# Flamingo block with two mixtures of experts: a three-bank ring in PSUM for the first attention, its denominators by DMA, and an earlier count of landed expert weights

### What does this kernel compute?

```python
dot = jnp.einsum('bhdt,bhds->bhts', q, k) / math.sqrt(HEAD_DIM)
mask = target_mask[:, :, :, None] * source_mask[:, :, None, :]
dot = mask * dot - (1.0 - mask) * NEG
amap = jax.nn.softmax(dot, axis=-1) * mask
out = jnp.einsum('bhts,bhds->bhdt', amap, v)
...
h = gelu(x @ we_gate[e]) * (x @ we_up[e])   # 8 experts, rows grouped by expert
y = h @ we_down[e]
```

### Which lines change?

Three things are changed in `attend`. First, `ps_m` gets a third bank and `ps_x` goes; the turned maxima take the place after the fourth maximum of a step and the picked numerators the place after the twelfth, so that a step uses 18 places of a ring of three (`place`, `bank`), and each writer waits for the reader of the place three before it (`bank_read`). Second, the fourth maximum of a block is issued behind `values`. Third, the denominators no longer pass through TensorE: SyncE writes the four rows of sums of each group to DRAM, reads the eight of a tile back as 128 x 32, VectorE inverts those 32 columns in one instruction at the end of even steps, and SyncE writes them out again and reads them back spread over 128 rows. The numerators are picked at the end of block 2 of odd steps, and multiplied after the first pair of reductions of block 3. In `experts_resident` SyncE counts expert e-2 as landed right after it has issued expert e.

```diff
@@ attend: shape of the ring, tiles @@
+    BANKS = 3
+    TURN_AT, PICK_AT = HC, 3 * HC + 1
+    def place(k):
+        return k + (k >= HC) + (k >= 3 * HC)
+    def bank(at):
+        return at % BANKS
+    def maximum_at(at):
+        return at - (at > TURN_AT) - (at > PICK_AT)
...
-        dsel = r.sb("dsel", [P, 2, P])
+        dens = r.sb("dens", [P, GH * 2 * T // P])
+        rdens = r.sb("rdens", [P, GH * 2 * T // P])
-        ps_m = r.ps("ps_m", [P, 2, 512])
+        ps_m = r.ps("ps_m", [P, BANKS, 512])
-        ps_x = r.ps("ps_x", [P, 512])
...
@@ GpSimd: dsel's memset and its two affine_selects are gone @@
@@ SyncE, step(j, g, u), between the mask's load and the loads of step j + 2 @@
+                if u % 2 == 1 and within(j, 5, NN + 4):
+                    i = 2 * g + u // 2 - 2
+                    sp.wait_ge(reciped, i + 1)
+                    if within(i, 1, NI):
+                        sp.sem_inc(apart, 1)
+                        sp.wait_ge(num_read, i)
+                    sp.dma_start(S["rden"].rearrange("h (a c) -> (h a) c", a=P // 8), rdens[:]).then_inc(rden_out, 16)
+                    sp.wait_ge(rden_out, 16 * i + 16)
+                    sp.dma_start(rden[:], S["rden"].unsqueeze(1).broadcast_to([8, HD, T])).then_inc(rden_in, 16)
+                if within(j, 3, NN + 3):
+                    c, q = (u - 3) % 4, (u - 3) % 2
+                    sp.wait_ge(o_copied, j - 2)
+                    sp.dma_start(S["den"][GH * q:GH * q + GH],
+                                 O[HD:P:32, c, :]).then_inc(den_out, 16)
+                if u % 2 == 0 and within(j, 4, NN + 4):
+                    sp.wait_ge(den_out, 16 * (j - 2))
+                    sp.dma_start(dens[:], S["den"].rearrange("h (a c) -> (h a) c", a=P // 8)).then_inc(den_in, 16)
...
@@ TensorE @@
+            def bank_read(n, g, u, at):
+                at -= BANKS
+                if at == PICK_AT:
+                    if u % 2 == 1 and within(n, 5, NN + 4):
+                        pe.wait_ge(num_read, 2 * g + u // 2 - 1)
+                        return
+                    at -= BANKS
+                if at == TURN_AT:
+                    if within(n - 1, 0, NN):
+                        pe.wait_ge(m_copied, n)
+                        return
+                    at -= BANKS
+                if at >= 0:
+                    pe.wait_ge(m_read, GH * HC * n + maximum_at(at) + 1)
+                elif not isinstance(n, int) or n > 0:
+                    pe.wait_ge(m_read, GH * HC * (n - 1) + maximum_at(at + GH * HC + 2) + 1)
 
             def maximum(n, g, u, k):
...
-                if not isinstance(n, int) or n > 0 or k >= 2:
-                    pe.wait_ge(m_read, GH * HC * n + k - 1)
-                nc.tensor.matmul(ps_m[:, k % 2, :], Q[0:MAXROW, u, h, t * P:t * P + P],
+                bank_read(n, g, u, place(k))
+                nc.tensor.matmul(ps_m[:, bank(place(k)), :], Q[0:MAXROW, u, h, t * P:t * P + P],
...
                         maximum(j, g, u, HC * s + 2)
-                        maximum(j, g, u, HC * s + 3)
                     if s == 0 and within(j - 3, 0, NN):
                         values(j - 3, (u - 3) % RING, HC - 1)
                     elif s > 0 and within(n, 0, NN):
                         values(n, w, s - 1)
+                    if within(j, 0, NN):
+                        maximum(j, g, u, HC * s + 3)
                     if s == 0 and within(j - 1, 0, NN):
                         pe.wait_ge(m_read, GH * HC * j)
-                        (waits on num_read, reciped or m_copied for ps_x)
-                        nc.tensor.transpose(ps_x[0:GH * HC, 0:P], ...)
+                        if within(j, 0, NN):
+                            bank_read(j, g, u, TURN_AT)
+                        nc.tensor.transpose(ps_m[0:GH * HC, bank(TURN_AT), 0:P], ...)
-                    if s == 1 and within(j, 4, NN + 4):
-                        (even steps: two matmuls with dsel into ps_x, then_inc(den_out, 1);
-                         odd steps: two matmuls with sel into ps_x, then_inc(picked, 1))
+                    if s == HC - 2 and u % 2 == 1 and within(j, 5, NN + 4):
+                        if within(j, 0, NN):
+                            bank_read(j, g, u, PICK_AT)
+                        elif within(i, 1, NI):
+                            pe.wait_ge(num_read, i)
+                        pe.wait_ge(o_copied, 2 * i + 2)
+                        for q in range(2):
+                            last = nc.tensor.matmul(ps_m[:, bank(PICK_AT), :], sel[:, q, :], O[:, 2 * (u // 2 % 2) + q, :],
+                                                    start=(q == 0), stop=(q == 1))
+                        last.then_inc(picked, 1)
@@ ScalarE: the copy of O waits for num_read in place of picked; mrow is read from ps_m's bank(TURN_AT) @@
@@ VectorE: the maxima are read from bank(place(k)) @@
-                    if u % 2 == 0 and half >= 4 and within(j, 4, NN + 4):
-                        dve.wait_ge(den_out, i + 1)
-                        ...
-                        q = slice((half - 4) * P, (half - 3) * P)
-                        nc.vector.reciprocal(rden[:, q], ps_x[:, q]).then_inc(reciped, 1)
-                    if u % 2 == 1 and half == 5 and within(j, 5, NN + 4):
+                    if u % 2 == 0 and half == 7 and within(j, 4, NN + 4):
+                        dve.wait_ge(den_in, 16 * i + 16)
+                        nc.vector.reciprocal(rdens[:], dens[:]).then_inc(reciped, 1)
+                    if u % 2 == 1 and half == 6 and within(j, 5, NN + 4):
                         dve.wait_ge(picked, i + 1)
-                        dve.wait_ge(reciped, 4 * i + 4)
+                        dve.wait_ge(rden_in, 16 * i + 16)
...
-                        nc.vector.scalar_tensor_tensor(out=res[:, b, :], in0=ps_x[:], scalar=gate[:, 0:1],
+                        nc.vector.scalar_tensor_tensor(out=res[:, b, :], in0=ps_m[:, bank(PICK_AT), :], scalar=gate[:, 0:1],
@@ experts_resident, SyncE @@
+            def count_landed(e):
+                sp.wait_ge(w_in[e], 48)
+                sp.sem_inc(w_upto, 1)
+
             for e in range(E):
...
                 sp.dma_start(wdn[:, e, :], ...).then_inc(w_in[e], 16)
-            for e in range(E):
-                sp.wait_ge(w_in[e], 48)
-                sp.sem_inc(w_upto, 1)
+                if e >= 2:
+                    count_landed(e - 2)
+            count_landed(E - 2)
+            count_landed(E - 1)
@@ scratch @@
+    dram("den", [8, T])
+    dram("rden", [8, T])
```

More of the change, by code:

```diff
@@ L505, in attend @@
         den_out = r.sem("den_out")
+        den_in = r.sem("den_in")
+        rden_out = r.sem("rden_out")
+        rden_in = r.sem("rden_in")
         reciped = r.sem("reciped")
@@ L530, in _ @@
         def _(pool):
-            nc.gpsimd.memset(dsel[:], 0.0).then_inc(made, 1)
             nc.gpsimd.memset(sel[:], 0.0).then_inc(made, 1)
             nc.gpsimd.memset(Vg[:], 0.0).then_inc(made, 1)
-            pool.wait_ge(made, 3)
+            pool.wait_ge(made, 2)
             for q in range(2):
-                v = dsel[:, q, 64 * q:64 * q + 64].rearrange("p (j d) -> p j d", j=GH)
-                nc.gpsimd.affine_select(out=v, in_=v, compare_op=ALU.not_equal, fill=1.0, base=-HD,
-                                        pattern=[[-32, GH], [0, HD]], channel_multiplier=1).then_inc(made, 1)
                 v = sel[:, q, 64 * q:64 * q + 64].rearrange("p (j d) -> p j d", j=GH)
@@ L543, in _ @@
                                         pattern=[[-32, GH], [-1, HD]], channel_multiplier=1).then_inc(made, 1)
-            pool.wait_ge(made, 7)
+            pool.wait_ge(made, 4)
             def step(j, g, u):
@@ L634, in _ @@
         def _(pe):
-            pe.wait_ge(made, 7)
+            pe.wait_ge(made, 4)
+            def bank_read(n, g, u, at):
[14 more added lines that the diff above has]
+                    pe.wait_ge(m_read, GH * HC * (n - 1) + maximum_at(at + GH * HC + 2) + 1)
             def maximum(n, g, u, k):
@@ L688, in step @@
                         values(n, w, s - 1)
+                    if within(j, 0, NN):
+                        maximum(j, g, u, HC * s + 3)
                     if s == 0 and within(j - 1, 0, NN):
                         pe.wait_ge(m_read, GH * HC * j)
-                        if u % 2 == 0 and within(j, 6, NN + 4):
-                            pe.wait_ge(num_read, i)
[L694 to L697, removed]
@@ L698, in step @@
-                        nc.tensor.transpose(ps_x[0:GH * HC, 0:P], negm[:, (u - 1) % 2, :], ident[:]).then_inc(m_turned, 1)
-                    if s == 1 and within(j, 4, NN + 4):
[L700 to L715, removed]
-                                                        start=(q == 0), stop=(q == 1))
-                            last.then_inc(picked, 1)
+                        if within(j, 0, NN):
+                            bank_read(j, g, u, TURN_AT)
@@ new lines, in step @@
```

(15 more changed lines are left out.)

2 lines of the change are left out of this document (removed).

### What did one profiled run look like?

The page is one execution under the profiler, slowest core; times in us unless marked ns, Lnnn a source line. Parts: engine busy times, 40 slices in busy tenths (PEclk is TensorE's granted clock), DMA queues, the critical chain, the costliest instruction groups (busy, mean ns, idle before and its releaser), DMA issues. The chain is left out here.

```text
span 2676.0 us, 32225 instructions
## 1 busy us (share of the span) xinstructions
PE 2055.6 (77%) x8472; PEld 1308.5 (49%) x8472; DVE 1267.2 (47%) x2379; ACT 828.6 (31%) x1522; POOL 1030.3 (38%) x1019
## 2 busy tenths in 40 slices
PE   4759999999432599997193999659999999779970
PEld 2412222222221355554192999648787878635430
DVE  6968878876554011111531677843333333211225
ACT  1115555555100122221012445213333333224313
POOL 2322222222377444444441121144545444324433
PEclk9969999999555799999555555559999999889985
DMA  5443323331004799999688998395101000184449
GB/s 154 161 100 64 73 63 64 72 66 40 27 24 153 202 295 305 300 296 234 181 253 191 232 224 185 99 337 205 46 1 47 0 16 0 62 284 90 87 71 180
DMA packets 280850, 367.21 MB, mean 137 GB/s; under 512 B 35813, under 2 KB 183749, under 8 KB 280773
## 3 DMA queue, kind: packets, MB, share of 16 engines
q1 hardware_dynamic: 233252, 290.39, 38.6%
q0 software_dynamic: 34720, 63.34, 11.7%
q10 hardware_dynamic: 12800, 12.58, 1.4%
HBM read 261.22 MB, written 105.04 MB: 137 GB/s over the span
## 5 line engine op out<-in xcount | busy, mean ns | idle before, releaser
L759 DVE TENSOR_REDUCE sm_negm<-sm_ps_m 128x1 f32<-128x512 f32 x512 | 326.1, 680 | 108.7 <-PE sm_ps_m L643 107.2
L732 ACT ACTIVATE sm_P<-sm_ps_s 128x1024 f32<-128x1024 f32 x256 | 248.2, 1021 | 188.3 <-PE sm_ps_s L652 186.9
L643 PE MATMUL sm_ps_m<-sm_K,sm_Q 105*128 105x512 bf16 x512 | 204.2, 400 | 58.8 <-DVE sm_negm L759 23.4
L2430 POOL TENSOR_TENSOR dn_wp<-dn_w,dn_wm 128x1024 fp32r<-128x1024 f32 x64 | 154.2, 2410 | 244.7 <-DVE dn_wm L2371 244.7
L2315 PE MATMUL dn_ps_g<-dn_dT,dn_wp 128*128 128x512 f32 x768 | 187.2, 393 | 28.2 <-POOL dn_wp L2430 28.1
L2301 PE MATMUL dn_ps_o<-dn_wdp,dn_hp 128*128 128x512 f32 x768 | 184.9, 390 | 5.4 <-DVE dn_hp L2391 5.4
L2385 DVE TENSOR_TENSOR dn_h<-dn_g,dn_ps_u 128x512 f32<-128x512 f32 x64 | 44.0, 687 | 305.2 <-ACT dn_g L2347 305.2
L2315 PE MATMUL dn_ps_u<-dn_dT,dn_wp 128*128 128x512 f32 x768 | 184.5, 389 | 0.0
L1545 PE MATMUL m0e_ps_g<-m0e_wgu,m0e_xeT 128*128 128x384 f32 x512 | 176.6, 488 | 0.0
L2315 PEld LDWEIGHTS dn_ps_g<-dn_dT,dn_wp 128*128 128x128 f32 x768 | 145.5, 190 | 60.0 <-issue 27.9
L643 PEld LDWEIGHTS sm_ps_m<-sm_K,sm_Q 105*128 105x128 bf16 x512 | 49.5, 97 | 232.4 <-DVE sm_negm L759 185.6
(11 more groups left out here) (346 smaller groups left out, 3883.9 us busy)
## 6 DMA issues: line engine op xcount, KB each, us to landing
m0e_wgu<-in_L_ffn_wg SPq DMA_DIRECT2D x64, 384.0 KB, 6.6
m0e_wgu<-in_L_ffn_wu SPq DMA_DIRECT2D x64, 384.0 KB, 7.8
m0e_wdn<-in_L_ffn_wd SPq DMA_DIRECT2D x64, 384.0 KB, 6.6
mx_D<-scr_nm SPq DMA_DIRECT2D x8, 2048.0 KB, 19.1
sm_Q<-scr_qs SPq DMA_DIRECT2D x192, 64.0 KB
sm_K<-scr_ks SPq DMA_DIRECT2D x192, 64.0 KB
mx_qs<-scr_xT SPq DMA_DIRECT2D x24, 512.0 KB
mx_ks<-scr_xT SPq DMA_DIRECT2D x24, 512.0 KB
```

Of the source, the lines that this page charges most:

```text
L643: nc.tensor.matmul(ps_m[:, k % 2, :], Q[0:MAXROW, u, h, t * P:t * P + P], Kk[0:MAXROW, u, h, :], start=True, stop=True).then_inc(m_scored, 1)
L732: nc.scalar.activation(Pe[:, 2 * (s % 2) + hp, :, :], ps_s[:, hp, :, :], ACT.Exp)\
L759: nc.vector.tensor_reduce(negm[:, u % 2, k:k + 1], ps_m[:, k % 2, :], AX.X, ALU.max, negate=True).then_inc(m_read, 1)
L2430: nc.gpsimd.tensor_tensor(wp[:, u, 1], w[:, :, :, bass.ds(P * ic, P)], wm[:], ALU.subtract)\
```

### How long did it take before?

| what | before |
|---|---|
| time, median of 3 runs | 2678.26 us (2673.29 to 2686.69) |
| profiled execution's own time | 2677.69 us |
| its span | 2676.0 us |
| PE busy | 2055.6 us (77%) |
| DVE busy | 1267.2 us (47%) |
| ACT busy | 828.6 us (31%) |
| POOL busy | 1030.3 us (38%) |
| mean granted TensorE clock | 0.827 of full speed |

### What happened to the run time?

New time over old: 0.9722, so faster.

| what | before | changed |
|---|---|---|
| time, median | 2682.36 us (4 runs) | 2605.78 us (4 runs, 2603.11 to 2612.1) |
| ratio to before | 1 | 0.9722, 95% interval 0.9687 to 0.9757 |
| profiled execution's own time | 2677.69 us | 2608.35 us |
| its span | 2676.0 us | 2606.6 us |
| last product of the attention (L778, now L814) starts | 683.18 us | 628.67 us |

Of the 69.4 us between the two profiled spans, 683.18 - 628.67 = 54.5 us come from the attention, 337.8 - 324.4 = 13.4 us from the last experts, and the remaining 1.5 us lie in the untouched stages between them. Those stages take 1648.0 to 1658.9 us in the profiles of this study, whatever the kernel, so a difference of a few us between two whole times says little; the attention's own end says more.

What follows compares the result with a forecast made beforehand. TensorE was taken to pace the attention; 67 us from steps 4 to 31, 2.4 from steps 2 and 3, 0 at the end and 16 from the last experts sum to 85.4 us, giving 2592 us, range 2572 to 2630.

Steps and rivals of the forecast that it cites:

- the rival of late maxima: Even steps: the maxima's DMA lands 1 us late for the next scores; 14 us lost, 2606 us; chance 0.09.
- TensorE paces, and the fourth maximum's wait of 0.30 us a block goes with the third bank: Attention blocks: new order and third bank remove the wait for a bank, 0.3 us from each block.
- Each maximum finds its bank free with 0.3 us or more to spare: Attention's ring of three banks: VectorE's lag settles at 0.4 us, so no maximum waits for a reduction; even step 11.44 us.
- The product's new stall, 1.2 us in odd steps: Block 3 of odd steps: its third maximum waits until VectorE has multiplied the numerators, 1.2 us with nothing to cover it.
- Denominator matmuls and reciprocals gone: Attention, per pair: 1.82 us of TensorE and the even step's 1.72 us go; one reciprocal of 0.4 us comes.
- A hop of 2.3 us, everything hidden with 0.8 us to spare: Denominators' way through DRAM: 2.3 us from a short DMA to its successor, hidden in both steps with about 0.8 us spare.
- The sign that I had named for being wrong: In the profile after, VectorE's idle time ending on a DMA, or an even step staying above 13 us.
- SyncE's slack of 2.6 us a step: SyncE's queue in attention: of 8.3 us a step waiting for scores, 2.6 us remain after shorter steps and added DMAs.
- Start: Attention's first steps: steps 2 and 3 gain 2.4 us from eight blocks at 0.30; steps 0 and 1 gain nothing.
- End: Attention's end: three hops and the way back against saved denominator matmuls; together 0.6 us, taken as 0, bounds -2 to +4.
- Last experts, 16 us: Last experts: counting expert 0 after issuing expert 2 starts gate_up 16.0 us earlier; gain 16 us, bounds 12 to 17.
- long hops: Denominators' DMAs through DRAM: hops 1.3 us longer than taken, costing 38 us, so 2630 us; chance 0.13.

Runs made afterwards that it cites:

- the old order: The changed kernel with the fourth maximum back ahead of values, three banks and all else as changed: 2598.80 us, ratio 0.9688.
- the experiment that removes it: The changed kernel with the product ahead of the seventh pair of reductions and the inverses' two DMAs issued by ScalarE: 2591.09 us, ratio 0.9680.
- the repeated kernel: The changed kernel itself, unaltered, measured once more on the same chip: 2603.84 us, ratio 0.9735.
- the count alone: The kernel before with only the count of landed experts changed: 2669.76 us, ratio 0.9956.
- the kernels whose SyncE waits ahead of its loads: The changed kernel with inverses' DMAs ahead of the loads and the product earlier, 2636.93 us; the same with the fourth maximum ahead of values, 2616.87 us.
- The kernel with later statistics: The changed kernel with even steps' row statistics moved from behind the fourth pair of reductions to behind the sixth: 2609.93 us, ratio 0.971.
- the order alone: The kernel before, two banks, with only the fourth maximum of a block issued behind values: 2670.35 us, ratio 0.995.
- the two with ScalarE's queue: The changed kernel with earlier product and inverses' DMAs issued by ScalarE, 2591.09 us; the same with the fourth maximum ahead of values, 2587.31 us.

### Why was the prediction right or wrong?

The direction and the stated range held (2592 forecast, 2572 to 2630, 2605.78 measured), but the gain was 74.6 us by the ratio, where 85.4 was forecast, and the time lies just outside the forecast's own 2580 to 2604. The measured time is also, almost to the digit, that of the rival of late maxima (2606 us); that is chance, as no scores waited for the maxima's DMA in the changed kernel's steady steps. By the forecast's steps:

- *TensorE paces, and the fourth maximum's wait of 0.30 us a block goes with the third bank*: right of the bank; with the old order the even step is 11.44 us, TensorE busy throughout. That the new order was part of the cure is wrong.
- *"Each maximum finds its bank free with 0.3 us or more to spare"*: this is the step that failed. I ran the ring over equal blocks and left out its two extra places. The turned maxima's place makes the next block's second maximum wait for the late fourth one (0.19 us), and the empty place 13 of even steps makes block 3 wait 0.50. No run takes away one of these places alone; that neither costs anything with the old order (11.44 us) shows that each does so only together with the late fourth maximum. Even steps are 12.16 and not 11.44 us: 0.72 x 13 = 9.4 us of the 14.9 by which the attention's 54.5 fell short of 69.4. Odd steps, at 14.56 and three of them longer, account for another 1.7.
- *The product's new stall, 1.2 us in odd steps*: right. 1.16 in the timeline, and 14.55 - 13.38 = 1.17 by the experiment that removes it.
- *Denominator matmuls and reciprocals gone*: right; the new reciprocal takes 0.34 us, 0.4 was taken.
- *A hop of 2.3 us, everything hidden with 0.8 us to spare*: nearly right, with the margin too large. The sign that I had named for being wrong, VectorE's idle time ending on a DMA, did show, in two odd steps and for 0.6 us in all, and with the product 1.2 us earlier VectorE stood for the inverses in all 13. The inverses' first hop took 2.8 us behind SyncE's loads, more than 2.3, and where no loads were under way 1.43, both from its issue to that of the DMA that waits for it, as SyncE's timeline of the changed kernel has them (start, duration):

```profile
400.72 0.36 SPq L636 DMA_DIRECT2D scr_rden<-sm_rdens  x1
403.54 0.64 SPq L638 DMA_DIRECT2D sm_rden<-scr_rden  x1
...
623.68 0.33 SPq L636 DMA_DIRECT2D scr_rden<-sm_rdens  x1
625.11 0.62 SPq L638 DMA_DIRECT2D sm_rden<-scr_rden  x1
```

  The same DMA with the same pieces of 128 bytes is fast in the second place, and issued ahead of the loads it took 1.4 us at the median, from ScalarE's queue beside them 3.2; so what adds the 1.4 us is the traffic of the loads and not its form. The rule of the Trainium skill, DMA: Bandwidth & Descriptors, "Specifications", that pieces under 512 bytes are written by read-modify-write, does not show as a long hop here.
- *SyncE's slack of 2.6 us a step*: right, 63.1 us in 26 steps are 2.4, though it has five short issues in a pair and not four.
- *Start*: 2.4 us were expected of steps 2 and 3, and the step from the second to the third transpose did not move (13.32 and 13.35 us). The first scores waited for the maxima's first trip, 3.87 us at 196.62, whose landing took up to 6.0 us in the burst of first loads. That is some 2 us of the shortfall, but it is not the kernel's alone: measured again, the same kernel had 12.30 us between those transposes. *End*: the last stretch from transpose to product grew from 29.07 to 29.88 us, my sum said 0.6 and I had taken 0. In it the scores waited 1.63 us for the maxima's DMA, which I had excluded.
- *Last experts, 16 us*: the mechanism is right and the term a little too large: 15.65 us at the start, 13.4 at the end in this pair of profiles, 16.9 in the repeated kernel's, about 14 over all of them. The late gather of the tenth block takes 0.3 to 2.0 us of it back; more matmuls at the lower clock level took 1.0 in this profile and nothing in the repeated one.
- Of the rivals, long hops and late maxima were not what took the gain; "the third bank doesn't do what it says" is refuted by the old order's 11.44 us; the queue as pace was there to be had, one edit away. "The product's stall is smaller" is refuted by the 1.16 us, and "last experts gain nothing" by the count alone.

### What carries over to other kernels?

When several uses share a ring of banks, write out the places of one whole period, the empty ones too, and ask of each writer which reader stands a ring's length before it; equal blocks hide the shift. A producer moved later for the sake of one wait moves its reader later for everyone three places on: here the third bank had already done the work. A wait among the DMA issues of one engine costs what is queued behind it: the same two DMAs were all but free on ScalarE's queue (TensorE stood 2.4 us for the maxima), and cost 31 us ahead of SyncE's loads, part of it as waits and part as a lower granted clock.

### What did the runs show of the hardware?

TensorE's clock fell in the midst of the attention in four of the thirteen profiled executions, though the engine was hardly idle. In two of them, the kernels whose SyncE waits ahead of its loads, it did so again and again (ten windows of 38 and six of 38 below 1.00, from 222 to 602 us). In the others it fell once. In the kernel with three banks and the old order, these windows around it show the granted clock (third column from the end):

```profile
318.00:323.00 5.00, 4.14 (x18) 1.28 (x13) 2.46 (x5) 2.29 (x3) 0.95 (x2) 1.00 0.17 57
323.00:328.00 5.00, 4.27 (x15) 1.03 (x16) 2.67 (x5) 0.86 (x2) 2.53 (x2) 0.66 0.50 131
328.00:333.00 5.00, 5.00 (x31) 1.50 (x30) 4.65 (x8) 4.23 (x6) 1.40 (x4) 1.00 0.63 98
```

A mean of 0.66 over 5 us, between the levels of 1.2 and 2.4 GHz, means that a part of it ran at 1.2. That odd step took 16.66 us, 2.2 more than its neighbours, and the group of values in it 1.91 us in place of 1.06. Ahead of it TensorE had been busy for 4.14 of 5 us; a wait of 1.59 us for the product, where 1.01 is usual, ran from there to 323.73. The kernel with later statistics had the same once (a step of 17.21 us, behind a wait of 2.03). A longer wait stood ahead both times, but it does not settle the matter: the changed kernel had waits of 1.58 and 1.57 us when measured again, and its clock stayed at 1.00. What decides it is open; no run was made for it. The kernels in which no maximum waits for the product or a late load (before, the count alone, the order alone, the two with ScalarE's queue) show no such step in their profiled executions, one each, which is too few to tell.
